# LN3 of the last three row blocks transposed on TensorE inside the projection, and both feed-forward sweeps begin with them

### What does this kernel compute?

```python
def attn(x, wq, wk, wv, wo):                 # H = 16 heads of 128
    q, k, v = (reshape(x @ w.T, (bs, s, 16, 128)) for w in (wq, wk, wv))
    scores = einsum('bshd,bstd->bsht', q * 128 ** -0.5, k)   # heads of one row
    out = einsum('bsht,bstd->bshd', softmax(scores), v)
    return out.transpose(0, 2, 1, 3).reshape(bs, s, 2048) @ wo.T

def ffn(x, w1, w2, w3):      # each w -> clip(round(w / (mean|w| + 1e-8)), -1, 1)
    return bitlinear(sigmoid(bitlinear(x, w1)) * bitlinear(x, w2), w3)

x = x + layernorm(attn(layernorm(x), wq, wk, wv, wo))        # D = 2048
x = x + layernorm(ffn(layernorm(x), w1, w2, w3))             # hidden 5632
```

### Which lines change?

The row blocks are taken in the order 5, 6, 7, 0, 1, 2, 3, 4 by both sweeps, and their homes in SBUF move with that order. LN3 of row tiles 20 to 31 (row blocks 5 to 7) is neither stored nor read back: TensorE transposes it by matmuls against the identity, in quads of four 128 x 128 blocks into PSUM banks 6 and 7, and ScalarE copies each quad to `ln3T`. Tiles 20 to 29 are transposed behind the second and fourth matmul group of tile `cb + 2`, tiles 30 and 31 behind steps 1 to 4 of sweep 1. The 80 transposing DMAs of row blocks 0 to 4 are issued behind the last projection matmul. Sweep 1 frees banks 6 and 7 (its second operand uses banks 3 to 5), so the bank order of sweep 2 changes, and the second set of eight weight tiles is quantized at steps 0, 1, 2, 4, 5, 6, 8, 10 in place of 0 to 7.

```diff
@@ -41,8 +41,18 @@
-STEPS = [(g, 2 * p + i) for p in range(4) for g in range(2) for i in range(2)]
-STEPS += [(g, rb) for g in range(2, 11) for rb in range(8)]
+RBO = [5, 6, 7, 0, 1, 2, 3, 4]
+STEPS = [(0, 5), (0, 6), (0, 7), (1, 5), (1, 6), (1, 7), (0, 0), (0, 1), (1, 0),
+         (0, 2), (1, 1), (0, 3), (1, 2), (0, 4), (1, 3), (1, 4)]
+STEPS += [(g, rb) for g in range(2, 11) for rb in RBO]
+CB_PE = 20
+QUAD_O = {4 * (cb + 2) + 1 + i: (cb, 2 * i) for cb in range(CB_PE, 30)
+          for i in range(2)}
+QUAD_F = {1: (30, 0), 2: (30, 2), 3: (31, 0), 4: (31, 2)}
@@ -62,7 +72,7 @@
         add(VISIT_O, 83 + 4 * i, "T", 44 * (i % 2) + i // 2)
-    t12 = {n: 8 + n for n in range(8)}
+    t12 = dict(zip((0, 1, 2, 4, 5, 6, 8, 10), range(8, 16)))
     t12.update({56 + i: 16 + i for i in range(8)})
@@ -181,8 +191,9 @@
-    ln3T = [tile(r2, 8192, 1 + i) for i in range(3)] + [
+    homes = [tile(r2, 8192, 1 + i) for i in range(3)] + [
         tile(r1, 8192, i) for i in range(4)] + [tile(r2, 8192, 0)]
+    ln3T = [homes[RBO.index(rb)] for rb in range(NCH)]
     r1_8 = r1.bitcast(F8)
@@ -320,7 +331,9 @@
-        s_l3T = sems("s_l3T", NCH)
+        s_l3T = sems("s_l3T", 5)
+        s_l3t = sem("s_l3t")
+        s_l3ev = sem("s_l3ev")
         s_x1m = sem("s_x1m")
@@ -340,6 +353,10 @@
+        def rows(cb):
+            return 4 * RBO[cb // 4] + cb % 4
@@ -414,24 +431,16 @@
                     load_xg(cb)
-                    if cb == 20:
-                        e.wait_ge(s_sc, 128)
-                        e.wait_ge(s_pv, 128)
-                    if cb >= 20:
-                        for i in range(3 * (cb - 20), min(3 * (cb - 19), 32)):
-                            transpose_ln3(i // 16, [i % 16])
-                for rb in range(2, 8):
-                    if rb == 3:
-                        e.wait_ge(s_omm, 128)
-                    if rb == 7:
+                e.wait_ge(s_omm, 128)
+                for rb in range(5):
+                    if rb == 4:
                         e.wait_ge(s_x2a, 32)
                     a, m, t = HID[rb % 2][i]
-                    e.dma_start(t, hid_h[rb][:, a * 512:(a + m) * 512]
+                    e.dma_start(t, hid_h[RBO[rb]][:, a * 512:(a + m) * 512]
                                 ).then_inc(s_hl[rb % 2], 16)
@@ -542,9 +551,10 @@
                             e.wait_ge(s_t3st[b], 16 * 22)
-                    e.wait_ge(s_x2st[cb % 3], 16 * (cb // 3 + 1))
+                    r = rows(cb)
+                    e.wait_ge(s_x2st[r % 3], 16 * (r // 3 + 1))
                     e.dma_start(tile(xr, 2048, cb % 2),
-                                x2_h[cb * 128:(cb + 1) * 128, :]
+                                x2_h[r * 128:(r + 1) * 128, :]
                                 ).then_inc(s_x2f[cb % 2], 16)
@@ -677,10 +687,12 @@
                         e.wait_ge(s_rstd, kn + 1)
-                        if b >= 2:
+                        if b < 2:
+                            e.wait_ge(s_l1t, 128)
+                        elif b < CB_PE + 2:
                             e.wait_ge(s_l3st[b % 2], 16 * (b // 2))
                         else:
-                            e.wait_ge(s_l1t, 128)
+                            e.wait_ge(s_l3t, 4 * (b - 1 - CB_PE))
                         e.tensor_scalar(tile(l1b, 2048, b % 2), xo[b % 3],
@@ -726,9 +738,9 @@
                         else:
-                            e.wait_ge(s_l3st[u % 2], 16 * 16)
+                            e.wait_ge(s_l3t, 44 + 4 * u)
                     e.tensor_tensor(
-                        tile(l1b, 512, 4 * (u % 2) + i), ps[4 + n % 3],
+                        tile(l1b, 512, 4 * (u % 2) + i), ps[3 + n % 3],
                         tile(sigb, 512, n % 2), ALU.mult).then_inc(s_hid, 1)
@@ -745,7 +757,7 @@
                         k = K_F + cb
-                        banks = (3, 1, 2, 0) if b % 2 == 0 else (7, 4, 5, 6)
+                        banks = (1, 2, 0, 3) if b % 2 == 0 else (6, 7, 4, 5)
                         for dc in range(4):
@@ -754,7 +766,8 @@
                                              ALU.mult, ALU.mult))
-                        e.tensor_tensor(b4[cb % 2], t4, col(cmr + cb), ALU.add
+                        e.tensor_tensor(b4[cb % 2], t4, col(cmr + rows(cb)),
+                                        ALU.add
                                         ).then_inc(s_b4, 1)
@@ -897,7 +910,17 @@
-                for m in range(134):
+                def ln3_evac(cb, q0):
+                    for q in (q0, q0 + 1):
+                        e.wait_ge(s_l3t, 4 * (cb - CB_PE) + q + 1)
+                        e.copy(ln3T[cb // 4].rearrange(
+                            "p (a b) -> p a b", a=16)[
+                                :, 4 * q: 4 * q + 4,
+                                cb % 4 * 128: cb % 4 * 128 + 128],
+                            ps[6 + q % 2].rearrange("p (a b) -> p a b", a=4)
+                        ).then_inc(s_l3ev, 1)
+                for m in range(132):
                     cb = m // 4
@@ -908,7 +931,9 @@
                         ln_rstd(K_O + 2 * (cb - 1))
-                    if m % 4 == 1 and cb >= 2:
+                    if m in QUAD_O:
+                        ln3_evac(*QUAD_O[m])
+                    if m % 4 == 1 and 2 <= cb < CB_PE + 2:
                         b = cb - 2
@@ -938,6 +963,8 @@
                                  ACT.Sigmoid).then_inc(s_sig, 1)
+                    if n in QUAD_F:
+                        ln3_evac(*QUAD_F[n])
                     if n % 4 == 1 and n > 1:
@@ -954,7 +981,7 @@
                         e.wait_ge(s_f4, cb + 1)
-                        e.dma_start(out_rows[8 * cb: 8 * cb + 8], xs
+                        e.dma_start(out_rows[8 * rows(cb): 8 * rows(cb) + 8], xs
                                     ).then_inc(s_ost[cb % 2], 16)
@@ -1071,6 +1098,24 @@
+                def ln3_quads(cb, q0):
+                    for q in (q0, q0 + 1):
+                        j = 4 * (cb - CB_PE) + q
+                        if q == 0:
+                            e.wait_ge(s_ln3, cb + 1)
+                        if j >= 2:
+                            e.wait_ge(s_l3ev, j - 1)
+                        elif j == 1:
+                            e.wait_ge(s_thr, 1)
+                        for i in range(4):
+                            at = (cb % 2) * 2048 + (4 * q + i) * 128
+                            ins = e.matmul(
+                                ps[6 + q % 2][:, i * 128:(i + 1) * 128],
+                                l1b[:, at:at + 128], ident, start=True,
+                                stop=True)
+                        ins.then_inc(s_l3t, 1)
@@ -1089,6 +1134,8 @@
                         slot(NCH - 1, SLOT_O[m])
+                    if m in QUAD_O:
+                        ln3_quads(*QUAD_O[m])
                     if m == 3:
@@ -1096,11 +1143,13 @@
                     (g, rb), i = STEPS[n // 4], n % 4
-                    if g == 0 and i == 0:
+                    if g == 0 and i == 0 and rb < 5:
                         e.wait_ge(s_l3T[rb], 256)
+                    elif g == 0 and i == 0:
+                        e.wait_ge(s_l3ev, 16 * (rb - 4))
                     for which in range(2):
                         z = 8 * g + 2 * i + which
-                        if rb == 0:
+                        if rb == RBO[0]:
                             e.wait_ge(s_qz, tcount("T", 44 * which + z // 2))
@@ -1110,16 +1159,20 @@
                         elif n == 0:
+                            e.wait_ge(s_smask, 128)
+                        elif n == 1:
                             e.wait_ge(s_ptev, 128)
-                        elif n == 1:
+                        else:
                             e.wait_ge(s_aev, 256)
                             ins = e.matmul(
-                                ps[4 * which + n % 3],
+                                ps[3 * which + n % 3],
                                 w12s[z % 16][:, Dc * 128:(Dc + 1) * 128],
                         ins.then_inc(s_x2m if which else s_x1m, 1)
+                    if n in QUAD_F:
+                        ln3_quads(*QUAD_F[n])
                     if n == N_S3 + 3:
@@ -1128,19 +1181,20 @@
                         cb = 4 * rb + b
-                        banks = (3, 1, 2, 0) if b % 2 == 0 else (7, 4, 5, 6)
+                        banks = (1, 2, 0, 3) if b % 2 == 0 else (6, 7, 4, 5)
                         if b == 0:
-                                e.wait_ge(s_sig if dc else s_smask,
-                                          352 if dc else 128)
-                            elif cb == 1:
-                                e.wait_ge(s_hid if dc else s_thr,
-                                          352 if dc else 2)
+                                e.wait_ge(s_sig if dc < 3 else s_hid,
+                                          350 + min(dc, 2))
+                            elif cb == 1 and dc == 1:
+                                e.wait_ge(s_thr, 2)
```

(2 more changed lines are left out.)

### Where does the old version spend its time?

One profiled execution on the slowest core, in us unless ns is written; L12 is line 12 of the kernel. 1 busy time (PEld: TensorE's weight loads), 2 busy tenths in 40 slices (PEclk: granted clock), 3 DMA queues, 4 the chain that ended last, 5 costly groups with the idle time before them and its releaser, 6 DMA issues.

```text
span 5849.5 us, 71315 instructions; the slowest of 8 cores (5774.5 to 5849.5 us)
## 1 busy us (share of the span) xinstructions
PE 5654.7 (97%) x27652; PEld 2618.3 (45%) x27652; DVE 1614.4 (28%) x2347; ACT 1460.6 (25%) x2831; POOL 231.1 (4%) x436
## 2 busy tenths in 40 slices
PE   5899999999999699999999999999999999999998
PEld 2455544554444244444444444444444444444443
DVE  1244433443276451021112222222210111111111
ACT  1155544554232222222222222222210000000000
POOL 1000000000000000000000000000000000000000
PEclk9999999999999899999999999999999999999887
DMA  9976666757778995232322222222222222222211
GB/s 206 229 260 225 226 238 230 256 203 238 213 214 215 195 224 147 97 130 105 112 80 106 100 108 103 106 104 107 107 79 99 99 92 96 97 97 97 83 44 43
DMA packets 230489, 849.89 MB, mean 145 GB/s; under 512 B 86928, under 2 KB 87056, under 8 KB 172304
## 3 DMA queue, kind: packets, MB, share of 16 engines
q0 software_dynamic: 59392, 384.86, 21.0%
q1 hardware_dynamic: 139920, 313.67, 19.4%
q10 hardware_dynamic: 30848, 146.81, 6.8%
HBM read 680.62 MB, written 181.40 MB: 147 GB/s over the span
## 4 chain that ended last, share of the span: by engine, by line
PE 92%; DMA 6%; SPq 1%; DVE 1%; issue 0%; ACT 0%; POOL 0%; DVEq 0%; ACTq 0%; POOLq 0%
PE ps L1117 42%; PE ps L1152 22%; PE ps L990 21%; PE ps L1086 5%; DMA wst<-As 2%; DMA xr<-x 1%; DMA wst<-wbf 1%; SPq L402 1%; DMA r<-wqkv 1%; DMA x2s<-xr 1%; DMA x2s<-qr 1%; PE ps L1006 0%; PE ps L1014 0%; PE ps L1026 0%; PE ps L1040 0%; PE ps L1056 0%
## 5 line engine op out<-in xcount | busy, mean ns | idle before, releaser
L990 PE MATMUL ps<-r,wst 128*128 128x512 bf16 x3888 | 869.2, 379 | 35.4 <-ACT r L885 25.2
L1117 PE MATMUL ps<-r,wst 128*128 128x512 bf16 x3840 | 835.3, 379 | 0.0
L730 DVE TENSOR_TENSOR l1b<-ps,smask 128x512 bf16<-128x512 f32 x352 | 243.5, 692 | 1866.2 <-PE ps L1117 1863.6
L1117 PE MATMUL ps<-r,ast 128*128 128x512 bf16 x3072 | 670.9, 379 | 0.0
L939 ACT ACTIVATE smask<-ps 128x512 f32<-128x512 f32 x352 | 209.9, 597 | 1844.4 <-PE ps L1117 1844.3
L1152 PE MATMUL ps<-r 128*128 128x512 fp8e4 x2688 | 614.2, 393 | 0.0
L990 PEld LDWEIGHTS ps<-r,wst 128*128 128x128 bf16 x3888 | 374.7, 98 | 467.8 <-issue 42.3
L1117 PEld LDWEIGHTS ps<-r,wst 128*128 128x128 fp8e4 x3840 | 375.7, 98 | 453.1
L1086 PE MATMUL ps<-r,wst 128*128 128x512 bf16 x2048 | 460.3, 386 | 80.7 <-DMA wst<-As 75.2
L1117 PEld LDWEIGHTS ps<-r,ast 128*128 128x128 fp8e4 x3072 | 301.0, 98 | 362.0
L1152 PEld LDWEIGHTS ps<-r 128*128 128x128 bf16 x2688 | 270.4, 101 | 341.2 <-issue 103.3
(11 more groups left out here) (95 smaller groups left out, 4715.5 us busy)
## 6 DMA issues: line engine op xcount, KB each, us to landing
qr<-w POOLq DMA_DIRECT2D x264, 1024.0 KB, 5.6
wst<-wbf SPq DMA_DIRECT2D x231, 512.0 KB, 5.6
hids<-l1b ACTq DMA_DIRECT2D x88, 512.0 KB, 2.7
q<-wbf SPq DMA_DIRECT2D x77, 512.0 KB, 6.6
xr<-x2s POOLq DMA_DIRECT2D x32, 1024.0 KB, 5.0
out<-xr ACTq DMA_DIRECT2D x32, 1024.0 KB
xr<-x POOLq DMA_DIRECT2D x28, 1024.0 KB, 8.2
xr<-x SPq DMA_DIRECT2D x26, 1024.0 KB, 12.5
```

The lines of the kernel that those rows point to most:

```text
L730: e.tensor_tensor(tile(l1b, 512, 4 * (u % 2) + i), ps[4 + n % 3], tile(sigb, 512, n % 2), ALU.mult).then_inc(s_hid, 1)
L990: ins = e.matmul(ps[n % 2], w[:, Dc * 128:(Dc + 1) * 128], ln1T[c % 2][:, Dc * 512:(Dc + 1) * 512], start=(Dc == 0), stop=(Dc == 15))
L1117: ins = e.matmul(ps[4 * which + n % 3], w12s[z % 16][:, Dc * 128:(Dc + 1) * 128], ln3T[rb][:, Dc * 512:(Dc + 1) * 512], start=(Dc == 0), s ...
```

### What were the times without the change?

| what | value |
|---|---|
| time, median of 3 runs | 5794.53 us |
| the profiled execution's own time | 5851.1 us |
| its span on the slowest core (core 4) | 5849.5 us |
| spans of cores 0 to 3 | 5774.5 to 5783.4 us |
| spans of cores 4 to 7 | 5828.5 to 5849.5 us |
| mean granted clock, cores 0 to 3 and 4 to 7 | 0.988 to 0.989 and 0.976 to 0.977 |
| projection, first to last matmul of L1086, core 4 | 1565.5 to 2117.3 us |

### Did it help?

Change in run time: -1.3%.

The changed kernel takes 5727.05 us, the median of 4 runs (5723.11 to 5732.36 us), against 5798.61 us before in the same comparison (5785.03 to 5839.08 us, 4 runs). The ratio is 0.9871, with a 95% interval of 0.9836 to 0.9906.

The account below looks back on a forecast made before the run. The prediction took TensorE to bound the kernel, held up in the projection by attention tile loads. Idle and clock of 89 us, less 10.6 us of quads and 16 us of waits, gave about 62 us less: 5732 us, range 5706 to 5768 us.

Parts of the forecast that it names:

- Idle and clock cost 89 us, all on TensorE's path: Projection, 1850 to 2120 us: TensorE idled 75.8 us and the lower clock cost 13 us, together 89 us.
- The 48 quads, of four 128 x 128 transposes each on TensorE, cost 10.6 us: Added TensorE work: 48 quads at 0.22 us each, 10.6 us in total.
- No wait in sweep 1 for the 80 moved DMAs: Sweep 1: the 80 transposing DMAs moved there cause no TensorE wait, as only row blocks 5 to 7 are needed first.
- 16 us of remaining or new waits, above all from the weight loads through one buffer: Projection: 16 us left for waits on tile loads, the residual chain and above all eight weight loads sharing one buffer.
- 5732 us: Forecast time of the whole changed kernel, about 62 us less than before; chance 0.60 of over 1% faster.
- The prediction's comparison of a weight load with a tile's matmuls: Projection: one weight load took 14.49 us, longer than a tile's 13.81 us of matmuls, with Sign and quantizing still to follow.

### Why was the prediction right, and what in it was not?

The main cause, shown: in the kernel before, TensorE was held up in the last twelve tiles of the projection by 32 transposing DMAs, which read LN3 back and were issued between the tile loads in the same queue. Leaving only these out of the kernel before took PE's (TensorE's) idle time in the projection from 78.8 to 23.0 us and the time to 5719.92 and 5728.79 us; putting 24 of them back into the changed kernel raised its idle from 16.7 to 45.7 us and its time from 5727 to about 5761 us; 24 plain loads of the same 128 KB in the same places gave 21.5 us of idle and 5728 to 5731 us. They cost in two ways. They held the queue: three of them kept the next tile load from being issued for 12.2 us in one turn of the kernel before. And they slowed loads beside them: that tile load, which ended TensorE's wait, landed in 25.07 us against 18.49 us in a like turn of the changed kernel (not every one was slow, the median of the stretch was 16.0 us). With the 24 put back, about half of the added idle was again tile loads (13.4 to 28.8 us); the other half was TensorE's own transposes waiting for LN3 (1.9 to 15.0 us), behind 1 MB weight loads that took 14.9 to 15.5 us on seven of the eight cores, in place of 8.5 to 10.6 with the plain loads. How much the kernel before would have gained from one of the two alone, no run shows.

- *Idle and clock cost 89 us, all on TensorE's path.* Right. The mean idle went from 78.8 to 16.7 us, 62.1 us less, and the granted clock in the last twelve tiles from 0.85 to 0.99. On the slowest cores the projection went from 551.8 to 491.2 us: 58.9 us less idle, 8.9 us more for the 40 quads inside it, and the 10.6 us that then balance the account I put down to the clock, where the prediction had 13. The busy time of the projection's matmuls shows 7.4 us of them (460.3 and 452.9 us).
- *The 48 quads, of four 128 x 128 transposes each on TensorE, cost 10.6 us.* Right. Pairs of quads stand in the changed kernel's chain with 0.45 us each, four matmuls in 0.22 us as the quads of LN1 before. Chain of the changed kernel, core 5 (start us, us, what; L1113 are the quads, L1131 the projection, L411 the residual load):

```profile
1916.05 0.45 PE ps L1113 x8
1916.50 3.45 PE ps L1131 x16
1919.95 0.45 PE ps L1113 x8
...
1924.83 14.65 DMA x2s<-xr
1939.59 0.62 SPq L411
1940.36 18.49 DMA wst<-As
...
1974.94 14.59 DMA x2s<-xr
```

- *No wait in sweep 1 for the 80 moved DMAs.* Right. Sweep 1 took 2433.9 us against 2431.3, of which 1.8 us are the last eight quads. With all 128 DMAs behind the projection but the old order of row blocks, TensorE waited 29.2 us at that place, so it is the order together with the three blocks already transposed that hides them.
- *16 us of remaining or new waits, above all from the weight loads through one buffer.* The size was near: 16.7 us of idle remain, some of it from the tiles before; that is partly luck, since 13.4 us of it are waits for tile loads. The reason, the weight buffer, was the step that failed. As the last lines above show, an x2 store of 14.65 us frees the buffer of a residual load, the residual load stands ahead of the next tile load in one queue, and that tile load takes 18.49 us. One turn of this loop, from the store at 1924.83 to the one at 1974.94 us, is 50.1 us for three tiles, which are 44.1 us of TensorE (three times 13.81 us and 0.9 us of quads). With the tile load issued ahead of the residual load, no core waited for one any more, the idle was 10.9 us, and the kernel took 5716 to 5721 us. What was left, 10.1 us of it, was quads waiting for LN3, with the quantizing of the weight tiles at 15.65 to 15.9 us a turn in the chain. The prediction's comparison of a weight load with a tile's matmuls pointed at a limit that stands near, but behind the one in force.
- *5732 us.* The sum said 62 us less, measured from 5794.53 us. The medians differ by 71.6 us; the traces account for about 61 (60.6 in the projection; 61.7 from core 0 to core 0). Averaged over every execution on record, with only the cores whose mean granted clock was at least 0.987 before (90 cores) and 0.993 after (30 cores), the spans are 5781.0 and 5717.9 us, 63.1 us less. The interval of the ratio reaches from 55 to 95 us on 5798.61 us, so the other 8 us, which lie in how far the slowest core stands above that mean, aren't shown to be an effect of the change.

The Trainium skill, "Advanced Engine Details and Errata", section "X-Bar Transpose (TRN2)", says that transposing DMAs are as fast as regular ones on this chip. In what they cost the kernel the runs here differ: 24 plain loads of 128 KB added 4.8 us of idle time and 24 transposing ones in the same places 29.0 us. A transposing one kept the issuing queue for a median of 1.3 to 2.0 us, by core, against 0.43 to 0.55 us. Their landing alone was no slower (13.5 against 16.7 us); the cost is in the queue and in what runs beside them.

### What carries over to other kernels?

Before moving data with transposing DMAs beside a stage that streams tiles, look at what stands behind them in the issuing queue and at the large loads beside them in other queues: here the price was paid by the next tile load and by the weight loads, not by the transposes. TensorE had the same work done for 0.22 us a quad where LN3 was in SBUF anyway, and choosing the order of the next stage so that it starts on those blocks spared the wait of 29 us that those DMAs cost ahead of that stage in the old order. When one loop is removed, work out the period of the next one (here the quantizing of the weight tiles, at 15.65 to 15.9 us a turn against 14.7 us of matmuls) before counting on the rest of the gain.

### What did the runs show of the hardware?

- The issue of a transposing DMA of 128 KB kept SyncE's queue for 1.2 us (median on core 5 of the changed kernel, 80 of them after the projection) and up to 16.1 us beside other traffic (core 1 of the kernel before); a plain load of the same 128 KB took 0.43 to 0.55 us (medians of the eight cores) and 2.5 us at most.
- With 24 transposing DMAs of 128 KB a stretch of 150 us had 12,115 packets under 512 B, with 24 plain ones 885, and weight loads of 1 MB beside them took 15.5 us against 9.9 us (medians).
- The granted clock followed the idle time of TensorE: 0.73 in the stretch from 1950 to 2000 us where the kernel before idled more than half (core 4), 0.99 in the changed kernel's last twelve tiles with 9% idle.
- For transposing 128 x 128 blocks the Trainium skill, "VectorE: DVE Perf Modes", section "The three transpose paths", gives 390 ns on TensorE and 1309 ns by DMA. In a row of four with the copies left to ScalarE, the trace has 0.056 us a block on TensorE, and for a DMA of four blocks 1232 ns of queue time and 4.8 us from issue to landing (medians, core 5).
